# Where the convolution's x tiles are loaded: into the image buffer from the sixth on, in place of three shared buffers

## Chip, cores and metric

The kernel runs on the 8 cores of one Trainium2 chip, each with two of the 16 images; no core exchanges anything with another. The metric is the device time of the slowest core, in microseconds. Engines are named as the profile names them: PE is TensorE (matmul; PEld its weight loads), ACT is ScalarE, DVE is VectorE, POOL is GpSimd, SP is SyncE, which here only issues transfers.

## What is computed

Two layers over x of (16, 64, 256, 256) in fp32:

```python
# layer 0, for each image
x_ft = rfft2(x)                                       # 16 x 16 low modes, positive and negative rows
out_ft[:, :16, :16] = einsum('bixy,ioxy->boxy', x_ft[:, :16, :16], w1)
out_ft[:, 240:, :16] = einsum('bixy,ioxy->boxy', x_ft[:, 240:, :16], w2)
h = gelu(irfft2(out_ft) + einsum('oi,bixy->boxy', conv_w, x) + conv_b + x)
x = group_norm(h, 32 groups) * gn_w + gn_b
# layer 1
f = fwht2(x)                                          # Walsh-Hadamard transform over rows and columns
f = einsum('oc,bchw->bohw', Wq, f)                    # quaternion 1x1 convolution
f = sign(f) * max(abs(f) - T, 0)
y = ifwht2(f) + x
```

## The kernel before

**Modes.** `modes` runs first, for both images of the core: it loads x in 16 pieces of 2 MB, transforms them to the low modes, loads the mode weights (`mode_w`, eight pieces of 2 MB, from ACT's queue), multiplies, and stores the product to HBM (`mixed_modes`). At its end it loads the first five x tiles of image 0 (`X_EARLY`, L198) and the modes of image 0 (`kept`).

**Images.** `images` then goes through each of the two images (index `b`) in these parts:

1. Rows (L604): 512 small matmuls of PE turn `kept` into `spec_rows`, the inverse transform along h. For image 0 they stand ahead of the convolution and nothing else runs on PE; for image 1 they lie among the first steps of image 0.
2. Convolution (`convolve`, L620): the image is 32 units of 1024 columns on 128 partitions (512 KB each). For each pair of units PE multiplies the x tile of each unit by `conv` (L630), adds the inverse transform along w from `spec_rows` (L640), and ACT takes the gelu out of PSUM into the unit's place in `image` (L736), a buffer of 16 MB, 128 x 32768. DVE takes statistics. Units 0 to 3 of image 1 are done in the last steps of image 0 (`next_conv`).
3. Group norm, then the mix (L680), unit by unit, with stores of the normed image to HBM (`normed`).
4. 32 steps of two output channels: ACT and DVE gather a step's values out of `image` into `gathered` (L742, L831), PE transforms (L689, L696), ACT, DVE and POOL threshold (`sign`, `soft`, `freq`), PE transforms back (L705, L714), DVE adds the normed value (`resid`, read from `normed`), SP stores y. The gather of step 31 is done while step 30 runs; from there on `image` holds nothing that is still read.

**x tiles.** There are eight x buffers (`x_bufs`): five in `xin`, and three that are `gathered`, `sign` and `soft` seen as fp32, each 512 KB, which the steps use for their own data. Tile j goes to buffer j % 8 and raises that buffer's semaphore `x_in`. PE waits for it at L626.

**SP's order** sets when loads go out. For image 0: tiles 5 to 7 at once, then each tile j from 8 on waits until the convolution of unit j - 8 is in PSUM (L548), then `kept` of image 1, then the stores of `normed`, then the steps. In step s of image 0 SP issues the `resid` loads of step s, then the y store of step s - 1, which waits for DVE's result. Tiles 0 to 4 of image 1 follow steps 6, 10, 14, 18 and 22. Tiles 5 to 7 go out in step 31 when the last step has left `gathered`, `sign` and `soft` (L574, L576), ahead of the y store of step 30; tiles 8 to 11 wait for units 0 to 3 (L582), ahead of the y store of step 31; tiles 12 to 31 each wait for unit j - 8, behind it. All these transfers are in one hardware queue, q1.

Of the kernel before, what the change touches and what calls it, by code (L numbers as in the profile page):

```python
# [16 lines left out]
C, H, W = 64, 256, 256  # L17
P = 128
# [9 lines left out]
FP32 = mybir.dt.float32  # L28
# [6 lines left out]
UNIT = 1024  # L35
# [3 lines left out]
ROW_UNITS = HL // ROWS  # L39
STEPS = C // 2  # L40

X_BUFS, SHARED = 8, 3
X_EARLY = X_BUFS - SHARED

PAIR = 2
BANKS = 2 * PAIR
# [6 lines left out]
CONV_AHEAD = 2 * PAIR  # L53
# [345 lines left out]
def images(nc, psum, x, mixed_dram, normed_dram, y_out, k, batch):  # L399
# [14 lines left out]
    with ExitStack() as ctx:  # L414
# [3 lines left out]
        def sem(name):  # L418
# [3 lines left out]
        image = k["image"]  # L422
# [4 lines left out]
        xin = k["xin"]  # L427
# [5 lines left out]
        gathered = sb("gathered", [P, 2, 2, 2, P])  # L433
        sign = sb("sign", [P, 2, UNIT], BF16)
        soft = sb("soft", [P, 2, 2, 2, W])
# [2 lines left out]
        along_h = sb("along_h", [P, 2, 2, H])  # L438
        resid = sb("resid", [P, 2, UNIT])

        x_bufs = [xin[:, n] for n in range(X_BUFS - SHARED)] + [
            t.rearrange("p (f q) -> p f q", f=2)
            for t in (gathered.rearrange("p o t f r -> p (o t f r)"), sign.rearrange("p s q -> p (s q)").bitcast(FP32),
                      soft[:, 0].rearrange("p o f w -> p (o f w)"))]

        parts = sb("parts", [P, 2 * ROW_UNITS, 6])
        st = sb("st", [P, 12])
# [5 lines left out]
        x_in = k["x_in"]  # L453
# [9 lines left out]
        step_gathered = [sem(f"step_gathered{o}") for o in range(2)]  # L463
        abs_made, relu_made = sem("abs_made"), sem("relu_made")
        soft_made, freq_made = sem("soft_made"), sem("freq_made")
# [10 lines left out]
        def in_psum(b, kind, index):  # L476

            slot, n = uses[b, kind, index]
            return full[slot], n
# [43 lines left out]

        def load_x(sp, index, j):

            sp.dma_start(x_bufs[j % X_BUFS].rearrange("p f q -> p (f q)"),
                         x[index, j]).then_inc(x_in[j % X_BUFS], 16)

        def copy_rows(engine, i, slot):

# [7 lines left out]
        @block.sync  # L538
        def _(sp):

            for n in range(2):
                sp.sem_inc(y_stored[n], 16)
            for j in range(X_EARLY, X_BUFS):
                load_x(sp, 0, j)
            for b in range(batch):
                for j in range(X_BUFS + (0 if b == 0 else CONV_AHEAD), ROW_UNITS):

                    sp.wait_ge(*in_psum(b, "conv", j - X_BUFS))  # L548
                    load_x(sp, b, j)
                if b + 1 < batch:  # L550

                    sp.wait_ge(*in_psum(b, "rows", SPEC_UNITS - 1))
                    load_kept(sp, k, mixed_dram, b + 1, (0, 1))
                for s in range(SPILLS):

                    last = (SPILL_FROM + (ROW_UNITS,))[s + 1]
                    sp.wait_ge(normed, b * ROW_UNITS + last)
                    if s == 0:
                        sp.wait_ge(first_half_normed, b + 1)
                    part = slice(UNIT * SPILL_FROM[s], UNIT * last)  # L560
                    sp.dma_start(normed_c[b, :, part], image[:, part]).then_inc(spilled[s], 16)
                for s in range(SPILLS):
                    sp.wait_ge(spilled[s], 16 * b + 16)
                for s in range(STEPS + 1):
                    if s < STEPS:
                        if not is_last(b, s):

                            sp.wait_ge(y_stored[s % 2], 16 * (b * (STEPS // 2) + s // 2 + 1))
                        for f in range(2):
                            sp.dma_start(layer_input(b, s).rearrange("p (o f w) -> p f o w", o=2, f=2)[:, f],  # L570
                                         normed_r[b, s, f]).then_inc(r_in[s % 2], 16)
                    if b + 1 < batch and s == STEPS - 1:

                        sp.wait_ge(*in_psum(b, "fwd_w", STEPS - 1))  # L574
                        load_x(sp, b + 1, X_BUFS - SHARED)
                        sp.wait_ge(freq_made, 2 * (b + 1) * STEPS)  # L576
                        for j in range(X_BUFS - SHARED + 1, X_BUFS):
                            load_x(sp, b + 1, j)
                    if b + 1 < batch and s == STEPS:
                        for j in range(X_BUFS, X_BUFS + CONV_AHEAD):  # L580

                            sp.wait_ge(*in_psum(b + 1, "conv", j - X_BUFS))  # L582
                            load_x(sp, b + 1, j)
                    if s >= 1:

                        result = layer_input(b, s - 1).rearrange("p (n w) -> p n w", w=W)
                        begin = 0
                        if is_last(b, s - 1):
                            begin = 2
                            sp.wait_ge(first_result, 1)  # L590
                            sp.dma_start(y_r[b, s - 1, :, 0:begin], result[:, 0:begin]).then_inc(last_half_stored, 16)
                        sp.wait_ge(*in_sbuf(b, "inv_w", s - 1))
                        sp.dma_start(y_r[b, s - 1, :, begin:], result[:, begin:]).then_inc(y_stored[(s - 1) % 2], 16)
                    if b + 1 < batch and s in X_LOADS_AFTER:

                        load_x(sp, b + 1, X_LOADS_AFTER.index(s))

            sp.wait_ge(last_half_stored, 16)
            for n in range(2):
                sp.wait_ge(y_stored[n], 8 * batch * STEPS + 16)  # L600

        @block.tensor
        def _(pe):
# [16 lines left out]
            def convolve(b, i):  # L620

                slots = [uses[b, "conv", i + n][0] for n in range(PAIR)]
                for n in range(PAIR):
                    pe.wait_ge(*slot_free(b, "conv", i + n))

                    pe.wait_ge(x_in[(i + n) % X_BUFS], 16 * (b * (ROW_UNITS // X_BUFS) + (i + n) // X_BUFS + 1))  # L626
                    for g in range(2):
                        half = slice(C * g, C * g + C)
                        for f in range(2):
                            pe.matmul(psum[C * f:C * f + C, 2 * slots[n] + g, :], k["conv"][half, :],  # L630
                                      x_bufs[(i + n) % X_BUFS][half, f, :], start=True, stop=False)
                if i == 0:
                    for u in range(SPEC_UNITS):

                        pe.wait_ge(*in_sbuf(b, "rows", u))
                for row in range(2):
                    for q in range(BANKS):
                        group = slice(NY * q, NY * q + NY)
                        for f in range(2):
                            mm = pe.matmul(psum[C * f:C * f + C, 2 * slots[q // 2] + q % 2, W * row:W * row + W],  # L640
                                           spec_rows[group, 4 * (i // PAIR) + 2 * row + f, :],
                                           k["inv_w"][group, :], start=False, stop=row == 1)
                        if row == 1 and q % 2 == 1:
                            mm.then_inc(full[slots[q // 2]], 1)
# [11 lines left out]
            for b in range(batch):  # L656
                for kind, i, slot in order:
# [33 lines left out]
                    elif kind == "fwd_h":  # L691

                        pe.wait_ge(*in_sbuf(b, "fwd_w", i))
                        for o in range(2):
                            for part in range(2):
                                mm = pe.matmul(psum[:, bank + o, :], k["wht"][:, :],  # L696
                                               along_w[:, part, 512 * o:512 * o + 512],
                                               start=(part == 0), stop=(part == 1))
# [248 lines left out]
def build(nc, a, out, batch):  # L947

    with ExitStack() as ctx:
        def sb(name, shape, dtype=FP32):  # L950
            return ctx.enter_context(nc.sbuf_tensor(name, shape, dtype))

        mixed_modes = nc.dram_tensor("mixed_modes", [NX, TILES, 2 * 3 * batch, YS * C], FP32, kind="Internal").ap()
        normed = nc.dram_tensor("normed", [batch, 2, C, HL, W], FP32, kind="Internal").ap()
        psum = ctx.enter_context(nc.psum_tensor("psum", [P, 8, 512], FP32))
        t = {
            "x_in": [ctx.enter_context(nc.semaphore(f"x_in{n}")) for n in range(X_BUFS)],
            "kept_in": ctx.enter_context(nc.semaphore("kept_in")),
            "image": sb("image", [P, HL * W]),
            "wht": sb("wht", [P, P], FP32R),  # L960
            "wht_full": sb("wht_full", [P, P]),
            "thr": sb("thr", [P, 2 * W]),
            "conv": sb("conv", [P, C]),
            "mix": sb("mix", [P, P]),
            "group": sb("group", [P, P]),
            "xin": sb("xin", [P, X_BUFS - SHARED, 2, 2 * W]),
            "inv_w": sb("inv_w", [P, W]),
            "inv_h": sb("inv_h", [P, H]),
            "kept": sb("kept", [P, TILES, 2, YS, HALF_O]),
            "cols": sb("channel_cols", [P, 3]),  # L970
        }
        modes(nc, psum, a, t, mixed_modes, batch)
        images(nc, psum, a["x_conv"], mixed_modes, normed, out, t, batch)
# [76 lines left out]
```

## Time and profile before

| | us |
|---|---|
| median of 3 runs | 897.95 (897.76 to 962.49) |
| profiled execution, time | 904.0 |
| its span, slowest core (core 6) | 902.0 |
| spans of the eight cores | 889.3 to 902.0 |
| PE busy, weight loads busy | 777.0 (86%), 641.0 (71%) |
| ACT, DVE, POOL busy | 543.1 (60%), 535.6 (59%), 307.3 (34%) |
| HBM read, written | 119.47 MB, 68.68 MB; 209 GB/s over the span |

The page is of core 6. The stages on it: modes to about 195 us, rows of image 0 to 210, convolution to 262, norm and mix to 333, steps to 555, convolution of image 1 to 603, its mix to 676, its steps to the end. A timeline row gives start, duration, engine, line, operation, what is written and read, how many instructions are merged, and in square brackets the idle time before them with what ended it. "issue" there means that nothing the profile shows was waited for. fp32 matmuls are counted in their hardware passes: 16 for the four calls of each of two units at L630.

### The profile page before, as it was taken

The page shows a single profiled execution, that of the slowest core. Times are in us where ns is not written, and L with a number is a line of the kernel's source. Part 1 is how long each engine was busy: PE and PEld are TensorE (multiplying, and loading weights), DVE is VectorE, ACT ScalarE, POOL GpSimd, SP SyncE. Part 2 cuts the span into 40 slices and gives each one's busy share as a digit, 9 for nine tenths or more (in the row PEclk, how much of TensorE's full clock was granted, in tenths as well). Part 3 has the DMA queues.
Part 4 walks back from the last instruction along what each step waited for, and adds up shares of the span by engine and source line. Part 5 has one row for each costly group of instructions (what it writes and reads, how often), then busy time and mean ns, then how long its engine had stood idle before and what let it go on. Part 6 is the DMA issues. An engine that isn't in the chain of part 4 may idle for free.

```text
span 902.0 us, 19582 instructions; the slowest of 8 cores (889.3 to 902.0 us)
## 1 busy us (share of the span) xinstructions
PE 777.0 (86%) x8340; PEld 641.0 (71%) x8340; DVE 535.6 (59%) x758; ACT 543.1 (60%) x693; POOL 307.3 (34%) x196
## 2 busy tenths in 40 slices
PE   3878976418959988999999999878987999999996
PEld 1335445314329988999999995228986999999995
DVE  0221311004874766887888876784775878788883
ACT  1111213204659945788787875568955777878772
POOL 0000000000000004778777782000003787777773
PEclk9998997667989999999999999998996999999998
DMA  8999879764947740456555557956760355555554
GB/s 262 326 332 328 287 230 331 247 223 126 328 134 292 326 176 3 158 172 209 184 190 176 180 183 235 326 188 268 291 235 1 120 179 159 176 164 164 182 160 148
DMA packets 93493, 189.42 MB, mean 210 GB/s; under 512 B 10848, under 2 KB 79072, under 8 KB 88288
## 3 DMA queue, kind: packets, MB, share of 16 engines
q1 hardware_dynamic: 89216, 170.32, 56.3%
q10 hardware_dynamic: 4192, 17.86, 6.2%
q8 instruction: 66, 1.08, 0.5%
q14 instruction: 19, 0.16, 0.1%
HBM read 119.47 MB, written 68.68 MB: 209 GB/s over the span
## 4 chain that ended last, share of the span: by engine, by line
PE 69%; DMA 17%; ACT 6%; DVE 3%; issue 3%; SPq 2%; ACTq 0%; DVEq 0%
PE psum L689 13%; PE psum L714 13%; PE psum L705 13%; PE psum L680 7%; PE psum L696 7%; DMA image<-x_modes 6%; PE psum L218 4%; PE psum L630 4%; DMA soft<-x_conv 3%; ACT image L726 3%; DMA normed<-image 3%; DMA mixed_modes<-rows 2%; PE psum L640 2%; DMA xin<-x_conv 2%; PE psum L249 2%
## 5 line engine op out<-in xcount | busy, mean ns | idle before, releaser
L823 POOL TENSOR_TENSOR soft<-soft,sign 128x1024 f32<-128x1024 f32 x64 | 146.2, 2285 | 576.8 <-ACT soft L803 576.8
L522 POOL TENSOR_TENSOR freq<-soft 128x512 f32<-128x512 f32 x128 | 160.9, 1278 | 5.0
L689 PEld LDWEIGHTS psum<-wht_full,gathered 128*128 128x128 f32 x1024 | 129.9, 199 | 12.0 <-issue 6.0
L689 PE MATMUL psum<-wht_full,gathered 128*128 128x128 f32 x1024 | 130.9, 283 | 5.8 <-ACT gathered L742 5.7
L714 PE MATMUL psum<-wht_full,along_h 128*128 128x128 f32 x1024 | 128.1, 279 | 6.7 <-DVE along_h L942 6.5
L714 PEld LDWEIGHTS psum<-wht_full,along_h 128*128 128x128 f32 x1024 | 122.0, 195 | 8.7 <-issue 8.7
L705 PE MATMUL psum<-wht_full,freq 128*128 128x128 f32 x1024 | 125.6, 276 | 0.0
L680 PE MATMUL psum<-mix,image 128*128 128x128 f32 x1024 | 118.7, 279 | 7.2 <-ACT image L726 5.1
L680 PEld LDWEIGHTS psum<-mix,image 128*128 128x128 f32 x1024 | 117.6, 196 | 8.0 <-issue 5.2
L705 PEld LDWEIGHTS psum<-wht_full,freq 128*128 128x128 f32 x1024 | 120.2, 193 | 0.3
L907 DVE TENSOR_TENSOR soft<-psum,thr 128x1024 f32<-128x1024 f32 x64 | 78.4, 1225 | 65.1 <-ACT psum L795 65.1
L736 ACT ACTIVATE image<-psum,channel_cols 128x1024 f32<-128x1024 f32 (+1 forms) x66 | 68.1, 1085 | 44.3 <-PE psum L640 44.3
L857 DVE BATCH_NORM_STATS2 parts<-image 128x6 f32<-128x512 f32 x128 | 78.8, 680 | 24.7 <-ACT image L736 24.7
L218 PE MATMUL psum<-image,fwd_h 128*64 128x512 f32 x256 | 67.1, 669 | 21.6 <-DMA image<-x_modes 21.6
L913 DVE TENSOR_TENSOR along_w<-psum,along_w 128x1024 fp32r<-128x1024 f32 x64 | 77.8, 1216 | 11.3 <-ACT along_w L799 11.3
L794 ACT ACTIVATE sign<-psum 128x1024 bf16<-128x1024 f32 x64 | 65.5, 1024 | 31.0 <-PE psum L696 31.0
L935 DVE SCALAR_TENSOR_TENSOR resid<-psum,resid 128x1024 f32<-128x1024 f32 x63 | 76.8, 1218 | 9.6 <-PE psum L714 9.5
L803 ACT ACTIVATE soft<-soft 128x1024 f32<-128x1024 f32 x64 | 67.7, 1058 | 22.7 <-DVE soft L907 22.5
L696 PE MATMUL psum<-along_w,wht 128*128 128x512 f32 x256 | 76.2, 420 | 6.0 <-DVE along_w L913 6.0
L351 DVE COPY cols<-psum 128x132 f32<-128x132 f32 x64 | 19.4, 381 | 99.9 <-PE psum L237 98.1
L726 ACT ACTIVATE image<-image,st 128x1024 f32<-128x1024 f32 (+1 forms) x64 | 77.1, 1226 | 1.4 <-DVE st L883 1.4
L799 ACT ACTIVATE along_w<-psum 128x1024 fp32r<-128x1024 f32 x64 | 65.3, 1020 | 9.7 <-PE psum L689 9.5
(66 smaller groups left out, 807.4 us busy)
## 6 DMA issues: line engine op xcount, KB each, us to landing
image<-x_modes SPq DMA_DIRECT2D x16, 2048.0 KB, 21.0
resid<-normed SPq DMA_DIRECT2D x126, 256.0 KB, 3.1
y<-resid SPq DMA_DIRECT2D x63, 512.0 KB, 3.8
normed<-image SPq DMA_DIRECT2D x12, 2048.0 KB, 6.8
xin<-x_conv SPq DMA_DIRECT2D x40, 512.0 KB, 8.5
image<-mode_w ACTq DMA_DIRECT2D x8, 2048.0 KB, 31.5
gathered<-x_conv SPq DMA_DIRECT2D x8, 512.0 KB, 9.6
sign<-x_conv SPq DMA_DIRECT2D x8, 512.0 KB, 8.4
```

Source lines behind the costliest of these rows:

```text
L218: mm = pe.matmul(psum[NPP * j:NPP * j + NPP, 2 * n + u, :], fwd_h[:, s, :], xin[:, g % BUFS, c0:c0 + 2, W * s:W * s + W], start=(s == 0), ...
L522: engine.tensor_tensor(freq[:, i % 2, s], part[:, :, 0], part[:, :, 1], op).then_inc(freq_made, 1)
L680: mm = pe.matmul(put, image[:, at:at + P], k["mix"][:, :], start=True, stop=True)
L689: mm = pe.matmul(psum[:, bank + o, at:at + P], gathered[:, o, t, f], k["wht_full"][:, :], start=True, stop=True)
L696: mm = pe.matmul(psum[:, bank + o, :], k["wht"][:, :], along_w[:, part, 512 * o:512 * o + 512], start=(part == 0), stop=(part == 1))
L705: mm = pe.matmul(psum[:, bank + o, H * t + P * s:H * t + P * s + P], freq[:, i % 2, s, o, P * t:P * t + P], k["wht_full"][:, :], start=Tru ...
L714: mm = pe.matmul(psum[:, bank + o, W * r + P * s:W * r + P * s + P], along_h[:, s, o, P * r:P * r + P], k["wht_full"][:, :], start=True, s ...
L726: act.activation(part, part, ACT.Identity, bias=offset, scale=scale).then_inc(normed, 1)
L823: pool.tensor_tensor(part, part, sign[:, i % 2, :], ALU.mult).then_inc(soft_made, 1)
L857: op = dve.bn_stats(parts[:, 2 * i + q, :], image[:, at:at + 512])
L907: dve.tensor_tensor(put, over, k["thr"][:, :].unsqueeze(1).broadcast_to([P, 2, 2 * W]), ALU.subtract).then_inc(copied[SLOT_OF["fwd_h"]], 1)
L913: dve.tensor_tensor(along_w[:, 1, :], psum_of("fwd_w"), along_w[:, 0, :].bitcast(FP32), ALU.subtract).then_inc(copied[slot], 1)
```

## The change

From the sixth tile on (j = 5), x tile j is loaded into the place in `image` that the gelu of unit j later fills, 1024 columns at 1024 j. Tiles 0 to 4 keep `xin`. So no buffer is shared with the steps and none is used twice in an image, and each tile has its own semaphore, 32 in place of 8. For image 0 all 27 tiles are issued at the start of `images`, with no wait. For image 1, SP waits in step 31 until both gathers of step 31 are done and issues tiles 5 to 12 (`X_SOON` = 8), ahead of the y store of step 30, and in the following pass tiles 13 to 31, ahead of the y store of step 31, with no wait.

```diff
-X_BUFS, SHARED = 8, 3
-X_EARLY = X_BUFS - SHARED
+X_EARLY = 5
+X_SOON = 8
...
-        x_bufs = [xin[:, n] for n in range(X_BUFS - SHARED)] + [
-            t.rearrange("p (f q) -> p f q", f=2)
-            for t in (gathered.rearrange("p o t f r -> p (o t f r)"), sign.rearrange("p s q -> p (s q)").bitcast(FP32),
-                      soft[:, 0].rearrange("p o f w -> p (o f w)"))]
+        x_tiles = [xin[:, j] for j in range(X_EARLY)] + [
+            image[:, UNIT * j:UNIT * j + UNIT].rearrange("p (f q) -> p f q", f=2) for j in range(X_EARLY, ROW_UNITS)]
...
-            sp.dma_start(x_bufs[j % X_BUFS].rearrange("p f q -> p (f q)"),
-                         x[index, j]).then_inc(x_in[j % X_BUFS], 16)
+            sp.dma_start(x_tiles[j].rearrange("p f q -> p (f q)"), x[index, j]).then_inc(x_in[j], 16)
...
-            for j in range(X_EARLY, X_BUFS):
+            for j in range(X_EARLY, ROW_UNITS):
                 load_x(sp, 0, j)
             for b in range(batch):
-                for j in range(X_BUFS + (0 if b == 0 else CONV_AHEAD), ROW_UNITS):
-
-                    sp.wait_ge(*in_psum(b, "conv", j - X_BUFS))
-                    load_x(sp, b, j)
...
-                        sp.wait_ge(*in_psum(b, "fwd_w", STEPS - 1))
-                        load_x(sp, b + 1, X_BUFS - SHARED)
-                        sp.wait_ge(freq_made, 2 * (b + 1) * STEPS)
-                        for j in range(X_BUFS - SHARED + 1, X_BUFS):
+                        for o in range(2):
+                            sp.wait_ge(step_gathered[o], (b + 1) * STEPS)
+                        for j in range(X_EARLY, X_EARLY + X_SOON):
                             load_x(sp, b + 1, j)
                     if b + 1 < batch and s == STEPS:
-                        for j in range(X_BUFS, X_BUFS + CONV_AHEAD):
-
-                            sp.wait_ge(*in_psum(b + 1, "conv", j - X_BUFS))
+                        for j in range(X_EARLY + X_SOON, ROW_UNITS):
                             load_x(sp, b + 1, j)
...
-                    pe.wait_ge(x_in[(i + n) % X_BUFS], 16 * (b * (ROW_UNITS // X_BUFS) + (i + n) // X_BUFS + 1))
+                    pe.wait_ge(x_in[i + n], 16 * (b + 1))
...
-                                      x_bufs[(i + n) % X_BUFS][half, f, :], start=True, stop=False)
+                                      x_tiles[i + n][half, f, :], start=True, stop=False)
```

## Rows read from the trace of the kernel before

**Rows 1.** The page's chain of waits that ended last, by line.

```profile
PE psum L689 13%; PE psum L714 13%; PE psum L705 13%; PE psum L680 7%; PE psum L696 7%; DMA image<-x_modes 6%; PE psum L218 4%; PE psum L630 4%; DMA soft<-x_conv 3%; ACT image L726 3%; DMA normed<-image 3%; DMA mixed_modes<-rows 2%; PE psum L640 2%; DMA xin<-x_conv 2%; PE psum L249 2%
```

**Rows 2.** Timeline of PE, convolution of image 0.

```profile
214.30 1.95 PE L630 MATMUL psum<-xin,conv 64*64 64x512 f32 x16
...
217.23 1.09 PE L630 MATMUL psum<-xin,conv 64*64 64x512 f32 x8
...
230.52 1.09 PE L630 MATMUL psum<-gathered,conv 64*64 64x512 f32 x8 [0.50 <-DMA gathered<-x_conv]
...
246.93 1.12 PE L640 MATMUL psum<-inv_w,spec_rows 32*64 32x256 f32 x32
...
260.51 1.12 PE L640 MATMUL psum<-inv_w,spec_rows 32*64 32x256 f32 x32
```

**Rows 3.** Timeline of PE, convolution of image 1, third and last pair.

```profile
555.35 1.09 PE L630 MATMUL psum<-xin,conv 64*64 64x512 f32 x8
...
601.96 1.12 PE L640 MATMUL psum<-inv_w,spec_rows 32*64 32x256 f32 x32
```

**Rows 4.** Windows: length, busy by engine, PEclk, DMA share, GB/s.

```profile
205.00:210.00 5.00, 3.04 (x189) 2.82 (x193) 0.00 (x0) 2.33 (x2) 0.00 (x0) 0.50 0.02 3
225.00:235.00 10.00, 9.50 (x172) 3.66 (x176) 7.91 (x14) 6.67 (x7) 0.00 (x0) 1.00 1.01 322
585.00:595.00 10.00, 9.33 (x144) 3.11 (x144) 7.42 (x12) 6.21 (x7) 0.00 (x0) 1.00 0.99 327
```

**Rows 5.** Timeline of PE, rows of image 0, ahead of its convolution.

```profile
195.71 2.82 PE L615 MATMUL psum<-inv_h,kept 64*32 64x64 f32 x176 [16.84 <-DMA kept<-mixed_modes]
201.38 2.11 PE L615 MATMUL psum<-inv_h,kept 64*32 64x64 f32 x128 [2.85 <-issue]
205.11 2.16 PE L615 MATMUL psum<-inv_h,kept 64*32 64x64 f32 x128 [1.62 <-issue]
209.12 1.48 PE L615 MATMUL psum<-inv_h,kept 64*32 64x64 f32 x80 [1.84 <-issue]
```

**Rows 6.** The page: PE's instruction queue (packets, MB, share), loads of mode weights.

```profile
q8 instruction: 66, 1.08, 0.5%
...
image<-mode_w ACTq DMA_DIRECT2D x8, 2048.0 KB, 31.5
```

**Rows 7.** DMA queues in windows 202.0:202.5, 235.0:235.5, 242.0:242.5 (250.5:251.0 reads the same).

```profile
q8 instruction: 1, 0.02, 15.6%
...
q8 instruction: 1, 0.02, 11.0%
...
q8 instruction: 1, 0.02, 11.9%
```

**Rows 8.** Timeline of PE, product with the mode weights.

```profile
150.67 4.12 PE L274 MATMUL psum<-image,kept_modes 128*12 128x128 f32 x127 [0.56 <-issue]
158.95 1.04 PE L274 MATMUL psum<-image,kept_modes 128*12 128x128 f32 x13 [4.16 <-issue]
```

**Rows 9.** Timeline of SP, issues of x tiles.

```profile
194.27 0.42 SPq L526 DMA_DIRECT2D soft<-x_conv  x1
214.41 6.18 SPq L526 DMA_DIRECT2D xin<-x_conv  x5
...
548.82 0.48 SPq L526 DMA_DIRECT2D gathered<-x_conv  x1
...
558.38 0.33 SPq L526 DMA_DIRECT2D xin<-x_conv  x1
...
591.18 0.71 SPq L526 DMA_DIRECT2D soft<-x_conv  x1
```

**Rows 10.** Landing times of tiles 5, 12 and 31 of image 1.

```profile
DMA to landing us min/median/max: 5.9/5.9/5.9
...
DMA to landing us min/median/max: 12.0/12.0/12.0
...
DMA to landing us min/median/max: 9.2/9.2/9.2
```

More of the change, by code:

```diff
@@ L956, in build @@
         t = {
-            "x_in": [ctx.enter_context(nc.semaphore(f"x_in{n}")) for n in range(X_BUFS)],
+            "x_in": [ctx.enter_context(nc.semaphore(f"x_in{n}")) for n in range(ROW_UNITS)],
             "kept_in": ctx.enter_context(nc.semaphore("kept_in")),
@@ L965, in build @@
             "group": sb("group", [P, P]),
-            "xin": sb("xin", [P, X_BUFS - SHARED, 2, 2 * W]),
+            "xin": sb("xin", [P, X_EARLY, 2, 2 * W]),
             "inv_w": sb("inv_w", [P, W]),
```

## The prediction

> **What bounds the kernel now.** I read the chain of waits on the page first [rows 1]. Matmuls of TensorE (PE) lead it. The only x loads of the convolution in it are `soft<-x_conv` 3% and `xin<-x_conv` 2%; its other transfers (`x_modes`, `normed`, `mixed_modes`) are left alone. So the change can act in the two convolution stretches, and just ahead of the first one. I then read PE's timeline in each, SP's timeline for when loads are issued, the time from issue to landing of single loads, and the DMA share by windows.
>
> Image 0 [rows 2]. A pair of units that waits for nothing takes 2.93 us (214.30 to 217.23). From 214.30 to the end of the last pair, 260.51 + 1.12 = 261.63, 47.33 us pass; 15 pairs at 2.93 are 43.9. So late tiles cost 3.4 us.
>
> Image 1 [rows 3]. From the pair at 555.35 to the end, 601.96 + 1.12 = 603.08, are 47.7 us; 14 pairs at 2.93 are 41.0. So 6.7 us lie there, and DMA, not PE, sets the pace: its share is 0.99 (1.01 in image 0) at 322 to 327 GB/s [rows 4].
>
> All waits for x are thus 10.1 us, 1.1% of the 902.0 us span. Nothing in the change reaches the mix or the 32 steps of an image, so this is the ceiling of its gain. A difference under 2% (18 us) is about what a measurement of this kernel can't tell from no change, and the ceiling is below that.
>
> **Ahead of image 0's convolution** PE turns modes into rows, 512 small matmuls, and its timeline shows three idle stretches that end in "issue": 2.85, 1.62 and 1.84 us [rows 5]. No semaphore releases them. Between them stand exactly 128 matmuls, with as many weight loads: 256 instructions. The instruction queue q8 moves 66 packets and 1.08 MB [rows 6], 16 KB a packet, one for 256 of PE's some 16,700 instructions (8340 matmuls, 8340 weight loads). So PE stands still here for its own code. A packet appears about 1.1 us after a block has begun (block 201.38 [rows 5], packet in the half microsecond from 202.0 [rows 7]), it lasts 15.6% of 8 engine-us = 1.25 us, and some 1.4 us later the next block begins. From block to block that is 3.73 and 4.01 us. The DMA engines were nearly empty then, 3 GB/s [rows 4].
>
> When they are full, it takes longer, and three places of the trace show it. (a) The first 48 of the 176 matmuls at 195.71 end at about 196.5; the next block begins at 201.38, 4.9 us later, with three x tiles just in the queue (the last issued at 194.27 [rows 9]). (b) In the convolution of image 0, up to eight tiles deep, 256 instructions at a time, PE's waits counted with them, blocks begin with the row at 230.52, late in the pair before 238.93, and with the row at 246.93 [rows 2], and packets start in the half microseconds from 235.0, 242.0 and 250.5 [rows 7]: 4.8, 4.0 and 4.0 us behind, mean about 4.2 in place of 1.1. With 0.9 to 1.25 us of packet and 1.4 us to the start a block takes 4.2 + 1.1 + 1.4 = 6.7 us. Nothing shows there, because PE needs 2.67 pairs, 7.8 us, for a block of convolution. (c) Under the loads of mode weights, eight of 2 MB [rows 6], a block begins at 150.67 and the next at 158.95, 8.28 us on [rows 8].
>
> **The change, part by part.**
>
> 1. *Tiles 8 to 31 of image 0 no longer wait for the convolution.* Before, SP has issued tiles 5 to 7 by 194.27 and then issues nothing until 214.41 [rows 9]. After, 24 more follow at about 0.43 us each, until about 205. 27 tiles of 0.524 MB are 14.2 MB; at 322 to 327 GB/s [rows 4] they take 43 to 44 us and end at about 239, while PE at 1.46 us a unit needs the last one past 255. The 3.4 us of waits go: **-3.4**. The loads of `kept` for image 1, behind them on SP, are issued before 220, and sooner than now, since SP no longer stands at the 24 waits ahead of them: nothing.
>
> 2. *The same loads now fill the DMA engines during the rows.* This is the new cost. Taking (b), 6.7 us a block, the four blocks grow from 4.9, 3.73, 4.01 and 5.18 (209.12 to 214.30, 80 matmuls of rows and 48 of the first pair, which PE itself fills) to 6.7 each: 1.8 + 3.0 + 2.7 + 1.5 = **+9.0**. Bounds: with (a), 4.9 us, 0 + 1.2 + 0.9 + 0 = 2.1; with (c), 8.28 us, 3.4 + 4.5 + 4.3 + 3.1 = 15.3, and 0.5 for each of two blocks of convolution, 16.3. I take (b), since the same x loads in the same queue, deep, are what will run. No row gives cover: PE is alone on the path here, ACT and DVE wait for its rows.
>
> The Trainium skill (Runtime: NRT & Kernel Launch, "Instruction fetch mechanics") says that code comes in blocks of 16 KiB, 256 instructions, which this trace bears out, and that "The cost of crossing a 16 KiB boundary is one DMA tail-bump, mostly hidden". The gaps of 1.62 to 2.85 us speak against the second half; by it part 2 would cost 0 in place of 9.0, and the sum would be a gain of 6.9.
>
> 3. *Image 1.* SP stands in its own order: it reaches the x loads at 548.82, behind the `resid` load of step 31 [rows 9]. The new wait for the last two gathers, which ran a step earlier, holds nothing, so loading starts no sooner than before. The bytes are the same too. What changes: tiles 5 to 12 go ahead of the y store of step 30, and 13 to 31 ahead of that of step 31, which now goes between tiles 11 and 12. Before, tile 12 lands at 558.38 + 12.0 = 570.4 and tile 31 at 591.18 + 9.2 = 600.4 [rows 10]: 19 tiles in 30.0 us, 1.58 us each. After, tile 5 lands as before, at 548.82 + 5.9 = 554.7 [rows 10]; 26 tiles and one y store of the same size follow, 27 x 1.58 = 42.7, so tile 31 is there at 597.4. With its matmuls (1.0) and those of the last rows (1.1) the convolution ends at 599.6, not 603.1: **-3.5**. Bounds: 0, if the DMA time is the same whatever the order, and -6.7, if PE is never kept waiting. The two y stores land later (the second near 600); who waits for them is SP's first `resid` load of image 1, behind the mix and its stores, over 50 us on. Code blocks take some 6.7 us here as well, less than the DMA-bound pace of PE, so nothing.
>
> 4. Semaphores (32 in place of 8), PE reading x out of `image`, and three buffers given back change no operation: 0. ACT writes a unit's place only when its convolution is done, a wait it has anyway.
>
> **The sum.** -3.4 + 9.0 - 3.5 = +2.1 us. Against the profiled execution (904.0 us, span 902.0) that is 906.1; the median of the runs is 897.95, 6 us under that execution, so I predict 897.95 + 2.1 = 900.0.
>
> **The rivals.**
>
> - *A: code loading stays as quick as at 196.5* (2.1 us) or hides (0). Then -3.4 - 3.5 + 2.1 = -4.8, 893.1 (891.1 with no loss). For it: the only sample in the rows themselves. Against: that had three tiles in the queue, not up to twenty. Chance 0.25.
> - *B: it is as slow as under the mode weights.* +16.3 - 3.4 - 3.5 = +9.4, 907.4. For it: that queue was as full in bytes; against: its packets are 16 KB, those of x 4 KB. 0.13.
> - *C: image 1 gives nothing*, DMA having been full before, 0.99 [rows 4]: +5.6, 903.6. Against: one store no longer lies ahead of the last tile. 0.12.
> - *D, clearly slower: the wait for code grows with the tiles queued*, 3.1 us for eight, 0.39 each. Blocks would begin 6.5, 11, 9 and 7 us apart, PE starting its second pair some 16 us late, and three blocks in image 1 would take 11 us in place of about 9: +16 - 3.4 + 2 = about +15, 913. It decides from about 0.5 us a tile on, where it passes 2%. Against: (b) at eight tiles is hardly slower than the slowest of (a)'s kind, and (c), with 16 MB queued at first, is 8.3. 0.05.
>
> The Trainium skill (DMA: Bandwidth & Descriptors, "Queues, rings and completion order") says that a DMA engine changes between queues after each packet. By that D would not occur, whatever the count of tiles; (c) agrees.
>
> My forecast has 0.42, other mishaps 0.03. The likeliest case's own range is 896 to 904. A to C span 891.1 to 907.4; with the mixed cases (C with B +12.9, A with part 3's full 6.7, -8.0) the range is 890 to 909 and leaves out about 0.1. Faster by over 2% is beyond the ceiling, 0.02; slower by over 2% needs D, 0.05; within 2% 0.93.
>
> **What would show it.** Right: PE's "issue" gaps ahead of the first convolution are longer (about 4 to 5 us each, and one more within the first pairs), q8 packets start some 4 us behind the blocks, DMA share near 1 from 195 to 239, no wait for x in image 0, first pair some 7.5 us later but the rest of the convolution 3.4 us shorter; in image 1 the last pair ends 3 to 4 us nearer to the start of its loads. Wrong: gaps as before (A), gaps over 7 us (D), or waits for x in image 1 summing to 6 us again (C).

## The result, and the profile after

| | before | after |
|---|---|---|
| median, us | 900.32 (6 runs, 897.76 to 1006.52) | 906.38 (6 runs, 906.01 to 907.95) |
| profiled execution, us | 904.0 | 907.55 |
| its span, slowest core | 902.0 (core 6) | 905.5 (core 0) |
| median span of the eight cores | 895.5 | 899.0 |

The ratio of the times is 1.0072, with a 95% interval of 1.0046 to 1.0098: the changed kernel is 4 to 9 us slower, under the 2% that counts as a difference. Forecast were 900.0 us with a range of 890 to 909, and +2.1 us on the time before.

Where the time went is seen in the rows ahead of the first convolution. PE's timeline of the kernel after (core 0), to set beside [rows 5] and [rows 2]:

```profile
197.80 2.81 PE L605 MATMUL psum<-inv_h,kept 64*32 64x64 f32 x176 [17.57 <-DMA kept<-mixed_modes]
204.96 2.15 PE L605 MATMUL psum<-inv_h,kept 64*32 64x64 f32 x128 [4.36 <-issue]
211.98 2.16 PE L605 MATMUL psum<-inv_h,kept 64*32 64x64 f32 x128 [4.87 <-issue]
218.73 1.48 PE L605 MATMUL psum<-inv_h,kept 64*32 64x64 f32 x80 [4.58 <-issue]
220.13 3.30 PE L620 MATMUL psum<-xin,conv 64*64 64x512 f32 x16
223.37 1.11 PE L630 MATMUL psum<-inv_w,spec_rows 32*64 32x256 f32 x30
225.90 0.64 PE L630 MATMUL psum<-inv_w,spec_rows 32*64 32x256 f32 x2 [1.42 <-issue]
...
563.69 1.09 PE L620 MATMUL psum<-xin,conv 64*64 64x512 f32 x8
...
607.74 1.12 PE L630 MATMUL psum<-inv_w,spec_rows 32*64 32x256 f32 x32
```

The same three idle stretches, between the same 128 matmuls, last 4.36, 4.87 and 4.58 us in place of 2.85, 1.62 and 1.84, and a fourth of 1.42 has come up two matmuls before the end of the first pair. Blocks of code follow each other after 7.02 us (204.96 to 211.98), 6.75 and 7.17. The instruction queue in the windows 209.5:210.0, 216.0:216.5 and 223.0:223.5, beside [rows 7]:

```profile
q8 instruction: 1, 0.02, 13.3%
...
q8 instruction: 1, 0.02, 13.6%
...
q8 instruction: 1, 0.02, 16.1%
```

Each packet starts 4 to 5 us after the block before it began (204.96, 211.98, 218.73). In the kernel before, with the DMA engines empty, it was 1.1 us. The windows of the kernel after, with DMA share and GB/s last, beside [rows 4]:

```profile
200.00:205.00 5.00, 0.65 (x45) 0.42 (x31) 0.00 (x0) 1.00 (x1) 0.00 (x0) 0.50 1.00 294
205.00:210.00 5.00, 2.11 (x128) 1.88 (x128) 1.23 (x1) 0.00 (x0) 0.00 (x0) 0.50 1.03 353
...
245.00:255.00 10.00, 10.00 (x172) 3.68 (x171) 8.35 (x14) 7.58 (x8) 0.00 (x0) 1.00 0.01 2
```

The DMA engines are full while PE waits for its code. They are idle in the second half of the convolution, when all x tiles have landed. The timeline of SP after, beside [rows 9]:

```profile
194.28 30.66 SPq L524 DMA_DIRECT2D image<-x_conv  x27
224.98 17.31 SPq L109 DMA_DIRECT2D kept<-mixed_modes  x8
...
556.28 4.18 SPq L524 DMA_DIRECT2D image<-x_conv  x8
560.50 0.66 SPq L583 DMA_DIRECT2D y<-resid  x1
561.20 29.23 SPq L524 DMA_DIRECT2D image<-x_conv  x19
590.47 1.04 SPq L583 DMA_DIRECT2D y<-resid  x1
```

One core's profile says little about eight. So the following table, and all that is said of stages below, is worked out from the timelines of all eight cores, and gives the median. Three stages are named. R is from the first row matmul of image 0 to the start of its second pair of units; C0 from there to the end of image 0's convolution; C1 from the third pair of image 1 to the end of its convolution. PE needs 43.97 for C0 and 41.0 for C1 when no tile is late.

| median of 8 cores, us | R | C0 | C1 |
|---|---|---|---|
| before | 19.3 | 46.1 | 47.9 |
| after | 28.9 | 44.0 | 44.5 |
| difference | +9.6 | -2.1 | -3.5 |

The stretch between C0 and C1 takes 293.0 before and 292.6 after, that from the end of C1 to the end 296.7 and 297.0. The three stages sum to +4.0 us, just under the interval of the ratio (+4.1 to +8.8); the median span of a core went up by 3.5.

Eight of the experiments below (all but those with at most eight and one tile queued, and the last two) ran on chips that granted PE a lower clock in part of the stretches, with the kernel before at 944 and 942 us: their times scatter, R and C1 of like versions agree with profiles at full clock within about 1 us except where it is said, and C0 is given only for cores that had full clock in it.

### The profile page after: what moved, and what is told of

It is laid out like the page before. It is cut to its first block, busy times and chain, and to the rows that moved or that the text cites. A ratio compares the mean times of both kernels' runs of the same rounds, so it can differ in the third digit from the quotient of the medians.

```text
span 905.5 us, 19583 instructions; the slowest of 8 cores (893.9 to 905.5 us)
## 1 busy us (share of the span) xinstructions
PE 773.9 (85%) x8340; PEld 639.9 (71%) x8340; DVE 533.4 (59%) x758; ACT 543.0 (60%) x693; POOL 306.9 (34%) x196
## 4 chain that ended last, share of the span: by engine, by line
PE 68%; DMA 14%; ACT 6%; issue 4%; SPq 3%; DVE 3%; POOL 1%; ACTq 0%; DVEq 0%
PE psum L679 13%; PE psum L704 12%; PE psum L695 12%; PE psum L670 8%; PE psum L686 7%; DMA image<-x_modes 6%; PE psum L218 5%; PE psum L620 4%; DMA mixed_modes<-rows 3%; PE psum L630 3%; ACT image L716 2%; DMA image<-x_conv 2%; SPq L524 2%; PE psum L249 2%; DMA normed<-image 2%
## 5 line engine op out<-in xcount | busy, mean ns | idle before, releaser
L726 ACT ACTIVATE image<-psum,channel_cols 128x1024 f32<-128x1024 f32 (+1 forms) x66 | 68.2, 1084 | 43.6 <-PE psum L630 43.6
```

## The experiments

Theory 1: PE's code is loaded behind the x tiles, and this makes R longer; C0 and C1 are shortened by the loads. Rivals: the loss comes from reading x out of `image`; code waits longer with each tile queued (D); image 1's gain is the order of the two y stores and not the earlier issue (near to C).

**Holding tiles 8 to 31** until PE has done its rows:

```diff
             for j in range(X_EARLY, ROW_UNITS):
+                if j == 8:
+                    sp.wait_ge(*in_psum(0, "rows", SPEC_UNITS - 1))
                 load_x(sp, 0, j)
```

> The changed kernel, but x tiles 8 to 31 of image 0 are issued only when the last rows are in PSUM, so that the DMA engines are empty while PE turns modes into rows, as before the change. Theory 1 (PE's code is loaded behind the x tiles): the idle stretches ahead of the first convolution shrink from 4.4, 4.9 and 4.6 us to about 2.9, 1.7 and 1.7, the stretch from the first row matmul to the second pair from a median of 28.9 us to 19.3, and no wait for x appears in image 0, the loads starting 4 us sooner than before the change. Time 906.4 - 9.6 = about 897, 0.4% under the kernel before. Rival (the loss comes from PE reading x out of the image buffer, or from the 32 semaphores): these stay, and so does the loss, 906.

R is 19.5 us, C1 44.5. On the two cores with full clock in C0 it is 43.97: no tile is late. The time was 940.0 beside 944.2 before, too scattered to tell the two apart. PE's timeline on one of these cores (core 4):

```profile
195.60 2.79 PE L607 MATMUL psum<-inv_h,kept 64*32 64x64 f32 x176 [15.68 <-DMA kept<-mixed_modes]
202.13 2.15 PE L607 MATMUL psum<-inv_h,kept 64*32 64x64 f32 x128 [3.74 <-issue]
205.59 2.14 PE L607 MATMUL psum<-inv_h,kept 64*32 64x64 f32 x128 [1.30 <-issue]
209.32 1.48 PE L607 MATMUL psum<-inv_h,kept 64*32 64x64 f32 x80 [1.59 <-issue]
```

The second and third stretch are as before; the first, which still has tiles 5 to 7 in the queue, is not short. PE reads x out of `image` through 32 semaphores as in the changed kernel, and the loss of R is gone. The place of the tiles costs nothing there; when they are loaded does.

**Holding all 27.**

```diff
+            sp.wait_ge(*in_psum(0, "rows", SPEC_UNITS - 1))
             for j in range(X_EARLY, ROW_UNITS):
                 load_x(sp, 0, j)
```

> As the run before, but tiles 5 to 7 wait too, so that all 27 loads of image 0 start when the last rows are in PSUM. Theory 1: the first idle stretch, which had these three tiles in the queue, shrinks as well, from 2.9 to about 1.7 us, so 1 us less than the run before, if no tile is late: tile 5 is wanted about 7 us after the loads start and lands after 4.3; the tiles come every 1.6 us and are wanted every 1.46, so tile 31 is at most 0.5 us late. About 896. Rival: the first stretch has another cause and stays 2.9 us; then 897 to 898.

R is 17.1 us, C1 44.6. The ratio, 0.9969 (0.9743 to 1.0195), tells nothing. C0 on the six cores with full clock in it is 44.0 to 46.2, median 45.5: tiles are late again, by more than the 0.5 us expected at most. The timeline of core 3 shows the first stretch gone short too:

```profile
188.73 2.81 PE L606 MATMUL psum<-inv_h,kept 64*32 64x64 f32 x176 [13.92 <-DMA kept<-mixed_modes]
192.58 2.15 PE L606 MATMUL psum<-inv_h,kept 64*32 64x64 f32 x128 [1.04 <-issue]
196.03 2.17 PE L606 MATMUL psum<-inv_h,kept 64*32 64x64 f32 x128 [1.31 <-issue]
199.76 1.48 PE L606 MATMUL psum<-inv_h,kept 64*32 64x64 f32 x80 [1.56 <-issue]
```

So the kernel before itself lost 2 us of R to its three early tiles, 1 us more than expected.

**Three tiles at most in the queue.**

```diff
             for j in range(X_EARLY, ROW_UNITS):
+                if j >= X_EARLY + 3:
+                    sp.wait_ge(x_in[j - 3], 16)
                 load_x(sp, 0, j)
```

> The changed kernel, but in image 0 tile j is issued only when tile j - 3 has landed, so that never more than three x tiles are in the queue while the DMA engines stay busy. If what a code block waits for is the number of tiles queued (theory 2): blocks about 4.9 us apart as at the one place of the kernel before with three tiles queued, gaps near 2.9 us, 28.9 - 5 = about 24 us from the first row matmul to the second pair, time about 901. If it is only that the engines are busy (theory 1 without depth): gaps of 4.4 to 4.9 us as with all 27 queued, time about 906.

R is 23.7 us (24 expected), about half way. The DMA engines were a little less full (share 0.83 to 0.93 on core 0 from 195 to 215, against 1.00 and more), so part of it may be that. How much is queued at a time counts, be it through the length of the queue or through how full the engines are. C1 is 46.2 us here though image 1 runs as in the changed kernel (44.5), so C1 of one profile can be off by 1.7. Ratio 1.0018 (0.9942 to 1.0094).

**Eight at most.** The same with 8 in place of 3.

> The changed kernel with at most eight x tiles queued in image 0. With three, the stretch from the first row matmul to the second pair took 23.7 us, with 27 it took 28.9. If the wait of a code block grows with every tile queued (rival D of the prediction), eight come near to three: about 25 us. If it levels off at about 4.2 us, which eight tiles showed in the convolution of the kernel before, it is 28 to 29 us.

R is 28.9 us, as with all 27; C1 44.3; a single run took 907.5 us, beside a median of 902.05 for the kernel before. PE's timeline (core 1):

```profile
202.31 2.15 PE L607 MATMUL psum<-inv_h,kept 64*32 64x64 f32 x128 [4.79 <-issue]
209.61 2.15 PE L607 MATMUL psum<-inv_h,kept 64*32 64x64 f32 x128 [5.14 <-issue]
216.62 1.48 PE L607 MATMUL psum<-inv_h,kept 64*32 64x64 f32 x80 [4.87 <-issue]
```

So the wait grows from none to three to eight tiles and then levels off: with eight and with 27 the engines are full alike (share 0.96 to 1.02 here and 0.97 to 1.05 there, core 1 from 195 to 210). Nor are 27 tiles ever on their way in the changed kernel: by issues and landings it is 13 or 14 at most, and 11 to 14 when the third and fourth block begin. Rival D, which had the wait grow by 0.39 us with every tile, would still want 1.2 us or more a block between eight and 11; it falls. That the wait levels off fits what the Trainium skill says (DMA: Bandwidth & Descriptors, "Queues, rings and completion order"), that a DMA engine goes on to the next queue after a packet. The growth from three to eight is what this kernel measured.

**One in flight.** The same with 1.

> The changed kernel with one x tile in flight at a time in image 0. Between a landing and the next tile's first packets the queue is empty for some 2 us, so code should find a free engine: blocks 3.8 to 4.5 us apart, 20 to 21 us from the first row matmul to the second pair; but the tiles come only every 4 us or so where PE wants one every 1.46, so image 0's convolution becomes bound by its loads, 27 x 4 = 108 us long in place of 44.

R is 17.2 us, shorter than the 20 to 21 expected and as short as with no load at all. Core 1:

```profile
198.03 2.15 PE L607 MATMUL psum<-inv_h,kept 64*32 64x64 f32 x128 [1.46 <-issue]
202.03 2.15 PE L607 MATMUL psum<-inv_h,kept 64*32 64x64 f32 x128 [1.85 <-issue]
205.49 1.47 PE L607 MATMUL psum<-inv_h,kept 64*32 64x64 f32 x80 [1.30 <-issue]
```

The engines were about half idle, though (share 0.36 to 0.62 in windows of 5 us within R, cores 0, 1 and 3), so this run doesn't tell a short queue from idle engines. C0 is 85.5 us in place of the 108 that I had worked out: five tiles had already landed during R, and the later ones came mostly 3.2 to 3.9 us apart, at most 5.1 (core 3). The time was 937.8 us.

**Image 1 at the old pace**, still in `image`:

```diff
             for b in range(batch):
+                for j in range(8 + CONV_AHEAD, ROW_UNITS if b else 0):
+                    sp.wait_ge(*in_psum(b, "conv", j - 8))
+                    load_x(sp, b, j)
...
-                        for j in range(X_EARLY, X_EARLY + X_SOON):
+                        for j in range(X_EARLY, 8):
                             load_x(sp, b + 1, j)
                     if b + 1 < batch and s == STEPS:
-                        for j in range(X_EARLY + X_SOON, ROW_UNITS):
+                        for j in range(8, 8 + CONV_AHEAD):
+                            sp.wait_ge(*in_psum(b + 1, "conv", j - 8))
                             load_x(sp, b + 1, j)
```

> The changed kernel with image 1's loads issued in the order and with the waits of the kernel before (tiles 5 to 7 ahead of the y store of step 30, each tile from 8 on after the convolution of the unit eight before it), still into the image buffer. Image 0 as changed. If the early issue of image 1 gave back its 3.5 us: the stretch from the third pair to the last grows from a median of 44.5 us to 47.9, time about 910. If the gain of image 1 came from the place of the tiles and not from their issue: 906.

C1 is 46.8 us, R 28.5. Ratio 1.0039 (0.9933 to 1.0145). C1 grew by 2.4 of the 3.5 us. What the other 1.1 us is, this run doesn't show; two profiles of one kernel differ by 0.3 to 0.8 in C1.

**The changed kernel, once more.**

> The changed kernel once more, beside the three that follow, since the chip of the last runs granted PE a lower clock (0.87 to 0.92) and its times scattered. Theory 1: +0.5 to +1.0% against the kernel before; from the first row matmul to the second pair 28.9 us (median of the cores), from the third pair of image 1 to its last 44.5 us.

R 28.0, C0 43.97 on all eight cores, C1 45.2; 927.8 us beside 942.0, with no interval. The stages repeat within 1 us. The times on that chip scatter too much to compare (924.98 to 1017.36).

**Holding all 27, once more.**

> The changed kernel with all 27 x loads of image 0 held until the last rows are in PSUM. Rows to second pair 17.1 us as in its first run (11.8 less than as changed, 2.2 less than before the change), image 1 as changed (44.5). Against the kernel before: -2.2 for the rows, -2.1 for the waits of image 0 if no tile is late, -3.5 for image 1, together -7.8 us, ratio 0.991. If only half of the waits of image 0 go, 0.993. Rival: the time of the slowest core follows other things, and the ratio is 1.00.

R 16.9, C1 44.9; C0 44.0 and 46.3 on the two cores with full clock in it. The time was 935.7 beside 942.0, which tells nothing either.

**The y store of step 31 first**, on top of the hold:

```diff
-                    if b + 1 < batch and s == STEPS:
-                        for j in range(X_EARLY + X_SOON, ROW_UNITS):
-                            load_x(sp, b + 1, j)
                     if s >= 1:
...
                         sp.wait_ge(*in_sbuf(b, "inv_w", s - 1))
                         sp.dma_start(y_r[b, s - 1, :, begin:], result[:, begin:]).then_inc(y_stored[(s - 1) % 2], 16)
+                    if b + 1 < batch and s == STEPS:
+                        for j in range(X_EARLY + X_SOON, ROW_UNITS):
+                            load_x(sp, b + 1, j)
```

> As the second run of this group (loads of image 0 held), but in image 1 the y store of step 31 goes ahead of tiles 13 to 31, as before the change it went ahead of tiles 12 to 31. If the order of that store is worth what the bytes say, the stretch grows by 1.6 us, 44.5 to 46.1; the other 1.9 of the 3.5 us that image 1 gained would then come from loads that no longer wait for PE. If the whole gain is the order, it grows to 47.9; if none, it stays at 44.5.

C1 is 47.1 us, 2.2 more than the 44.9 with the store behind, and nearly what it was before the change (47.9, and 47.4 in the second profile of the kernel before). The time, 938.8 beside 942.0, has no interval. But C1 can't carry this alone: on five cores the granted clock fell for a while within it, as here on core 6 (PEclk 0.66 in the window), and the three cores that kept full clock have a C1 of 44.9 to 45.0.

```profile
590.00:600.00 10.00, 7.97 (x92) 2.79 (x96) 4.32 (x8) 2.46 (x4) 0.00 (x0) 0.66 0.99 305
```

PE's clock bears less on when the tiles land, since here SP waits for no convolution before it issues them. From the issue of image 1's first x load that is not early (tile 5) to the landing of tile 31 it takes 50.3 us here and 48.2 with the store behind (medians of eight cores; on the three cores at full clock 49.2 to 49.9). Before the change it was 51.7, after it 48.3. So the order of this one store is worth 2.1 us of landing, 1.2 by the three cores alone.

**All of image 1's x loads ahead of both y stores**, on top of the hold:

```diff
-                        for j in range(X_EARLY, X_EARLY + X_SOON):
-                            load_x(sp, b + 1, j)
-                    if b + 1 < batch and s == STEPS:
-                        for j in range(X_EARLY + X_SOON, ROW_UNITS):
+                        for j in range(X_EARLY, ROW_UNITS):
                             load_x(sp, b + 1, j)
```

> The run before with all 27 x loads of image 1 ahead of both y stores, of steps 30 and 31. If tile 31 is late by the bytes that lie ahead of it (theory: one store of 0.52 MB is 1.6 us), the stretch from the third pair of image 1 to its last goes from 44.5 to 42.9 us, close to the 41.0 that PE needs. If it is late by the DMA rate alone, or the y store matters to someone, it stays at 44.5 or grows.

C1 is 42.3 us, 2.5 less than with one store ahead, with all eight cores at full clock in it; C0 is 45.3. Tile 31 lands 46.1 us after the first load, 2.1 sooner (46.7 in the profile of the repeat below). The time was 929.0 beside 942.0, with no interval. One store of 0.52 MB ahead of the tiles is thus worth some 2 us, near the 1.6 of its bytes at the rate of a tile. So about 2 of the 3.5 us that image 1 gained are the order of one store; by the ways of reckoning above it is 1.2 to 2.5.

**The kernel before and this version again**, on a chip with full clock:

> The kernel before once more, for a profile beside the three that follow. Rows to second pair 19.3 us (median of the cores), second pair to the end of image 0's convolution 46.1, third pair of image 1 to its last 47.9, as in its first profile, wherever PE is granted its full clock.

R 19.2, C0 45.9, C1 47.4; the time was 901.1 us.

> The version with image 0's loads held until the rows are done and all of image 1's x loads ahead of both y stores, once more for its time. Stages of its first profile (medians): 16.5, 45.3 and 42.3 us, against 19.3, 46.1 and 47.9 before the change: -2.8 - 0.8 - 5.6 = -9.2 us, ratio 0.990. If the slowest core follows other things, 1.00.

892.64 us against 902.05 before: ratio 0.9876 (0.9824 to 0.9929). R 16.6, C0 46.0, C1 42.6. This version is 1.2% faster than the kernel before. The interval excludes an equal time, but the gain is under the 2% that counts as a difference here. The changed kernel itself did not run on this chip; the version with eight tiles queued took 907.5 us there. C0 is not shorter than before the change (45.3 was expected): the 27 loads now start with the convolution, and tile 31 lands 43.8 us into C0, beside 43.6 in the kernel before. SP's timeline on core 4 shows the price: the y stores go out some 27 us late. Nothing waits for them (from the end of C1 to the end it takes 296.5 us, 296.1 in the kernel before beside it):

```profile
548.06 29.65 SPq L524 DMA_DIRECT2D image<-x_conv  x27
577.76 9.05 SPq L581 DMA_DIRECT2D y<-resid  x2
```

| median of 8 cores, us | R | C0 | C1 |
|---|---|---|---|
| before, two profiles | 19.3, 19.2 | 46.1, 45.9 | 47.9, 47.4 |
| after, two | 28.9, 28.0 | 44.0, 44.0 | 44.5, 45.2 |
| tiles 8 to 31 held | 19.5 | 44.0 (2 cores) | 44.5 |
| all held, two | 17.1, 16.9 | 45.5 (6 cores), 44.0 and 46.3 (2 cores) | 44.6, 44.9 |
| at most 1, 3, 8 queued | 17.2, 23.7, 28.9 | 85.5, 44.0 (4 cores), 44.0 | 44.9, 46.2, 44.3 |
| image 1 at the old pace | 28.5 | 44.0 | 46.8 |
| all held, y store of 31 first | 16.5 | 46.2 (6 cores) | 47.1 |
| all held, y stores last, two | 16.5, 16.6 | 45.3, 46.0 | 42.3, 42.6 |

## Why the prediction was right, and where a size was off

*Late tiles of image 0, -3.4.* Right in kind: no x wait is left, C0 is 43.97 on every core of the kernel after. The size was off: -2.1. I had read 3.4 from the slowest core alone, which had the longest C0 of the eight (47.3, median 46.1).

*Code loaded behind the x tiles, +9.0.* Right, +9.6: four blocks at 6.2 to 7.2 us on core 0 where I had put 6.7, with the fourth gap inside the first pair. Holding the loads takes it away, and one tile in flight does not bring it back. Choosing the row of the same x loads, eight deep, over those with three tiles (4.9 us) and with mode weights (8.28) was what made this term.

*Image 1, -3.5.* The size was met, -3.5 in this pair of profiles, with some luck: over all profiles with the same order of SP in image 1 the gain lies between 1.2 (the three-tile run, C1 46.2) and 3.6. The reason holds in the main: tile 31 landed 3.4 us sooner after the first load (51.7, then 48.3), where 3.0 was worked out (600.4, then 597.4), and the order of the y store of step 31 is about 2 of it. What PE does behind that landing took 2.3 to 3.5 us, where I had put 2.1.

*SP issues 24 loads at 0.43 us each, until 205.* Wrong: the 27 took 30.66 us, until 224.94. The first dozen or so went out 0.4 to 0.7 us apart on most cores, the later ones mostly 1 us or more apart, with 11 to 14 on their way. So `kept` followed at 224.98, not before 220, and tile 31 landed at 243.3 on core 0, not at 239. It cost nothing: no tile was late, and `kept` is wanted much later.

*The sum.* +2.1 was forecast, the stages sum to +4.0, the times say +4 to +9. The direction was forecast and the measured time lies in the range, but the loss was about three times as large in the times. At 906.4 it lies outside the 896 to 904 that I gave this case, and next to rival B's 907.4; it is the blocks, not the time, that tell the two apart. 0.72% of 900.3 is 6.5 us, 4.4 more than forecast: 1.3 are the x waits read off one core, 0.6 the code. The remaining 2.5 I can't place: it is the difference between the stages' medians and the time of the slowest core over runs, and no stage shows it.

*Rivals.* A (code loading not slowed) fell with the first timeline. B (8.28 us a block) fell, 7.6 being the longest on any core of the changed kernel. C (image 1 gives nothing) fell, though it was right that the engines were full: about 2 of the 3.5 us are the order of one store. D fell with eight tiles queued giving what all 27 issued at once do; of the twenty in the queue that I had reckoned with, no more than 14 were ever on their way.

The Trainium skill's line that crossing a block is "mostly hidden" (Runtime: NRT & Kernel Launch, "Instruction fetch mechanics") holds in the convolution and the steps, where a block lasts 7.8 us or more. It does not hold in the rows, where PE uses a block up in 2.1 us: there a crossing showed 1.0 to 1.9 us of idle PE with empty engines, and 4.4 to 5.1 with full ones, on the cores shown.

## What to carry to other kernels

The run of 512 short matmuls was bound here by the loading of its own code, and that loading shared the DMA engines with the data. In a kernel with such a run, look for gaps that end in "issue" at every 128 matmuls, and try it without bulk loads under them. Prefetching earlier is free only if the queue it fills has nothing urgent beside it; here holding the loads until the rows were done was worth 12 us of R, and cost 1.5 to 2 us of C0. Where a stretch is bound by DMA, the order in the queue is what can be moved: put stores for which nobody waits behind the loads that set the end.

## What I had not expected

The wait for a code packet depended on how much was queued, up to a point: R was 17.2, 23.7 and 28.9 us with at most 1, 3 and 8 tiles of 0.5 MB in the queue, and 28.9 with no limit, when at most 14 were on their way. One tile at a time cost the code nothing that the profile shows, with the engines about half idle. And SP, which issued the first loads in 0.4 us each, was held once 11 or more were on their way: 27 loads took 30.66 us, 19 took 29.23.
